# Weighted one-hots from PSUM and addresses ahead of the first sum, in the gather passes of a four-layer graph network

## The edit

The weights `exd` stay in SBUF, and ScalarE copies them once more, to a PSUM tile `ps_e`, from which VectorE now reads them for the product into `Em`; the product waits for that copy too (semaphore `exe`). The new tile takes a bank, and `ps_y` and `ps_d` now share one; waits keep their users apart. The addresses of the four additions are computed in registers before the first of them, and ahead of the waits of the batch. `accT`, the gathers and TensorE's products are as before.

```diff
--- before.py
+++ after.py
@@ -1049,13 +1049,15 @@
         Em = sm("Em", [P, 2, 4, H, NBD])
         ps_t = pm("pst", [P, 4, P])
         ps_s = pm("pss", [P, HC, 4, P])
-        ps_d = pm("psd", [P, 4, C])
+        bank = pm("psdy", [P, 512])
+        ps_d = bank[:, 0:4 * C].rearrange("p (u c) -> p u c", u=4)
+        ps_y = bank[:, 256:256 + 3 * NBD].rearrange("p (v n) -> p v n", v=3)
+        ps_e = pm("pse", [P, 4, H])
         ps_g = [pm(f"psg{i}", [P, 4, 3, NBD]) for i in range(2)]
         ps_x = pm("psx", [P, 4, S2, HC, GT])
-        ps_y = pm("psy", [P, 3, NBD])
         with ExitStack() as rs:
             rings = [rs.enter_context(nc.semaphore(f"{tag}_ring{r}")) for r in range(RING)]
-            names = ("zero clear turn row ctl peak group A adst drop keep spread sel R scale D dc lx dx exd hot E agg take grow "
+            names = ("zero clear turn row ctl peak group A adst drop keep spread sel R scale D dc lx dx exd exe hot E agg take grow "
                      + " ".join(f"oh{r}" for r in range(ROWS)))
             with phase(nc, tag + "m", names, rings) as (block, s):
                 oh_s = [s[f"oh{r}"] for r in range(ROWS)]
@@ -1133,6 +1135,10 @@
                             else:
                                 act.wait_ge(s["D"], x + 1)
                                 act.activation(exd[:, x % 3], ps_d[:, :, :], ACT.Exp).then_inc(s["exd"], 1)
+                            act.wait_ge(s["exd"], x + 1)
+                            if x >= 1:
+                                act.wait_ge(s["E"], x)
+                            act.activation(ps_e[:, :, :], exd[:, x % 3], ACT.Copy).then_inc(s["exe"], 1)
 
                 @block.tensor
                 def _(pe):
@@ -1157,6 +1163,8 @@
                                 pe.wait_ge(s["R"], c // PER + 1)
                             if c >= 1:
                                 pe.wait_ge(s["exd" if S2 == 1 else "dc"], c)
+                            if c % PER == 0 and c >= 2 * PER:
+                                pe.wait_ge(s["grow"], c // PER - 1)
                             for u in range(4):
                                 mm = pe.matmul(ps_d[:, u, :], stack[:, c % ROWS, u, :],
                                                R[:, c // PER % 2, (c % PER) * 4 + u, :], start=True, stop=True)
@@ -1203,6 +1211,7 @@
                             if (e + 1) % PER == 0 and (e + 1) // PER < NG:
                                 g = (e + 1) // PER
                                 pe.wait_ge(s["spread"], g)
+                                pe.wait_ge(s["exd" if S2 == 1 else "dc"], c + 1)
                                 if g >= 2:
                                     pe.wait_ge(s["grow"], g - 1)
                                 if H > 1:
@@ -1246,20 +1255,24 @@
                         f = c - 3
                         if 0 <= f < NBT:
                             four = dve.value_load(quads[0:1, f:f + 1], min_val=0, max_val=2 ** 31 - 1)
-                            at = [((four >> (8 * u) if u else four) & 255).with_bounds(min_val=0, max_val=DB - 1) for u in range(4)]
+                            at = [dve.compute_val(((four >> (8 * u) if u else four) & 255).with_bounds(min_val=0, max_val=DB - 1))
+                                  for u in range(4)]
+                            places = [accT[:, :, bass.ds(at[u], 1), :] for u in range(4)]
+                            for here in places:
+                                dve.lower_ap(here)
                             if f % PER == 0 and f >= PER:
                                 g = f // PER
                                 dve.wait_ge(s["take"], f * 4)
                                 dve.wait_ge(s["scale"], g)
-                                here = accT[:, :, bass.ds(at[0], 1), :]
+                                dve.wait_ge(s["exd" if S2 == 1 else "dc"], f + PER)
+                                here = places[0]
                                 by = ps_y[:, :, :] if H > 1 else ps_y[:, 0:1, :].broadcast_to([P, 3, NBD])
                                 dve.tensor_tensor(here, by.unsqueeze(2), here, ALU.mult).then_inc(s["grow"], 1)
                                 dve.wait_ge(s["grow"], g)
                             dve.wait_ge(s["agg"], f + 1)
                             if f == 0:
                                 dve.wait_ge(s["clear"], 1)
-                            for u in range(4):
-                                here = accT[:, :, bass.ds(at[u], 1), :]
+                            for u, here in enumerate(places):
                                 if f or u:
                                     dve.wait_ge(s["take"], f * 4 + u)
                                 dve.tensor_tensor(here, ps_g[f % 2][:, u].unsqueeze(2), here, ALU.add).then_inc(s["take"], 1)
@@ -1283,13 +1296,14 @@
                                                   kl[:, g * GT:(g + 1) * GT].unsqueeze(2).broadcast_to([P, GT, NBD]),
                                                   ALU.is_equal).then_inc(s["hot"], 1)
                             dve.wait_ge(s["exd"], c + 1)
+                            dve.wait_ge(s["exe"], c + 1)
                             dve.wait_ge(s["hot"], h0 + c // PER + 1)
                             if c >= 2:
                                 dve.wait_ge(s["agg"], c - 1)
                             dve.tensor_tensor(Em[:, c % 2],
                                               hot[:, c // PER % 2, (c % PER) * 4:(c % PER) * 4 + 4].unsqueeze(2)
                                               .broadcast_to([P, 4, H, NBD]),
-                                              exd[:, c % 3].unsqueeze(3).broadcast_to([P, 4, H, NBD]),
+                                              ps_e[:, :, :].unsqueeze(3).broadcast_to([P, 4, H, NBD]),
                                               ALU.mult).then_inc(s["E"], 1)
                         if 0 <= b < NBT and b % PER == PER - 1:
                             g = b // PER
```

## What the kernel has to compute

```python
# first layer
scores = h_src @ a_s + h_tgt @ a_t
mx = jnp.maximum(jax.ops.segment_max(scores, tgt, num_segments=N), -1000000000.0)
ex = jnp.exp(scores - mx[tgt])
se = jax.ops.segment_sum(ex, tgt, num_segments=N)
agg = jax.ops.segment_sum(h_src * (ex / (se[tgt] + 1e-10))[:, None], tgt, num_segments=N)
# third layer, 8 heads of 32
e = a_src[src] + a_dst[dst]
e = jnp.where(e > 0, e, NEG_SLOPE * e)
ex = jnp.exp(e - jax.ops.segment_max(e, dst, num_segments=N)[dst])
denom = jax.ops.segment_sum(ex, dst, num_segments=N)
out = jax.ops.segment_sum(h[src] * (ex / denom[dst])[:, :, None], dst, num_segments=N)
# the second layer is an attention with three rounds; the fourth a product with a rotation matrix
```

## Where the time went without the edit

| | us |
|---|---|
| median of 3 runs (lowest to highest) | 7110.98 (7107.94 to 7120.33) |
| the profiled execution's own time | 7118.27 |
| its span | 7116.5 |
| busy: PE / DVE / ACT / POOL | 4316.4 / 5146.7 / 1186.1 / 4288.2 |
| L1069 gathers into `hg`, 992, busy | 1014.1 |
| L1265 additions to `accT`, 992, busy | 255.0 |
| L1289 products into `Em`, 248, busy | 187.3 |

### One profiled run, no edit

How to read it: one execution, slowest core, us unless ns; L and a number is a source line. 1 busy time by engine, 2 the same in 40 slices (tenths; PEclk the granted TensorE clock), 3 DMA queues, 4 the chain that set the end, 5 groups by cost and what they waited for, 6 DMA issues and landing times. The chain is left out here.

```text
span 7116.5 us, 179398 instructions
## 1 busy us (share of the span) xinstructions
PE 4316.4 (61%) x60555; PEld 3474.0 (49%) x60555; DVE 5146.7 (72%) x12108; ACT 1186.1 (17%) x2828; POOL 4288.2 (60%) x3974
## 2 busy tenths in 40 slices
PE   0000288885425554788887788886888875355541
PEld 0000166663214443677775677764777754233321
DVE  6999877776535556678774687865787855588877
ACT  0000022220011110122220122210222211222210
POOL 5888777776357760477760677741777720677720
PEclk9999999996555556999998999998999987555555
DMA  1000000001044441677722677614777500444420
GB/s 30 1 4 1 1 1 1 1 1 27 10 102 131 131 118 41 195 216 209 211 71 79 194 218 208 193 34 124 209 214 210 149 19 28 96 112 110 111 58 18
DMA packets 708570, 691.60 MB, mean 97 GB/s; under 512 B 234981, under 2 KB 589355, under 8 KB 708165
## 3 DMA queue, kind: packets, MB, share of 16 engines
q0 software_dynamic: 227328, 446.06, 22.8%
q1 hardware_dynamic: 480846, 240.51, 12.2%
HBM read 766.03 MB, written 77.58 MB: 119 GB/s over the span
## 5 line engine op out<-in xcount | busy, mean ns | idle before, releaser
L1671 POOL DMA_INDIRECT kvring<-kvtab,oth x1776 | 1800.9, 1014 | 821.4 <-issue 436.4
L1069 POOL DMA_INDIRECT e_hg<-htab,oth_d x992 | 1014.1, 1022 | 820.4 <-issue 764.1
L1722 PE MATMUL ea_pss<-ea_qb,ea_kT 128*128 128x128 f32 x7104 | 1016.5, 276 | 0.0
L1722 PEld LDWEIGHTS ea_pss<-ea_qb,ea_kT 128*128 128x128 f32 x7104 | 942.5, 193 | 16.0
L1766 ACT ACTIVATE ea_kT<-ea_pst 128x512 f32<-128x512 f32 x888 | 482.1, 595 | 1832.7 <-PE ea_pst L1710 1832.7
L1792 DVE TENSOR_TENSOR acc<-ea_psg,acc 128x64 f32 x1776 | 399.3, 225 | 426.6 <-PE ea_psg L1733 345.4
L1710 PE MATMUL ea_pst<-ident,kvring 128*128 128x128 f32 x3552 | 485.4, 280 | 306.8 <-DMA kvring<-kvtab,oth 304.7
L241 POOL DMA_INDIRECT steps<-or_rec,or_rplacei x392 | 566.5, 1445 | 135.7 <-issue 135.7
L1806 DVE TENSOR_REDUCE ea_sc<-ea_pss 128x64 f32<-128x1024 f32 x444 | 540.6, 1218 | 46.9 <-PE ea_pss L1722 46.9
L1710 PEld LDWEIGHTS ea_pst<-ident,kvring 128*128 128x128 f32 x3552 | 384.1, 141 | 380.6 <-DMA kvring<-kvtab,oth 217.4
L1834 DVE TENSOR_TENSOR ea_mix<-ea_hot,ea_psg 128x1024 f32<-128x1024 f32 (+1 forms) x444 | 542.2, 1221 | 0.1
(11 more groups left out here) (506 smaller groups left out, 8321.2 us busy)
## 6 DMA issues: line engine op xcount, KB each, us to landing
ea_qb<-qtab SPq DMA_DIRECT2D x1776, 64.0 KB
qtab<-at_qst SPq DMA_DIRECT2D x75, 512.0 KB, 3.3
kvring<-kvtab,oth POOLq DMA_INDIRECT x1776
e_stack<-ohtab SPq DMA_DIRECT2D x744, 32.0 KB
kvtab<-at_kvst SPq DMA_DIRECT2D x75, 256.0 KB, 2.7
e_hg<-htab,oth_d POOLq DMA_INDIRECT x992
ea_mk<-mtab SPq DMA_DIRECT2D x444, 3.0 KB
htab<-Hd SPq DMA_DIRECT2D x2, 3200.0 KB, 11.7
```

What stands on the lines that cost most here:

```text
L1069: pool.indirect_dma_start(out=hg[:, b % RING, u, :], out_offset=None, in_=htab, in_offset=bass.IndirectOffsetOnAxis(ap=oth[:, b * 4 + u:b ...
L1671: pool.indirect_dma_start(out=kv[:, b % R, u, :], out_offset=None, in_=kvtab, in_offset=bass.IndirectOffsetOnAxis(ap=oth[:, b * QB + u:b * ...
L1722: mm = pe.matmul(ps_s[r % 2][:, u, k * 2 * HN:(k + 1) * 2 * HN], kT[:, r % 2, u, k, :], qb[:, r, u, :], start=False, stop=True, skip_group ...
```

## Measured

The edit hardly moved the run time (-0.22%).

| | before | after |
|---|---|---|
| median (lowest to highest), us | 7109.29 (7104.29 to 7120.33) | 7096.03 (7093.7 to 7099.59) |
| span of the profiled execution, us | 7116.5 | 7092.4 |
| passes of the first layer, first to last addition to `accT`, us | 2077.2 to 2684.9: 607.7 | 2071.8 to 2676.0: 604.2 |
| passes of the third layer, the same, us | 6148.1 to 6868.6: 720.5 | 6139.9 to 6845.8: 705.9 |

The ratio is 0.9978, with a 95% interval of 0.997 to 0.9987: faster, by 13 us, a sixth of what was forecast, and outside the range. The interval leaves open whether the gain is over 0.2%. In the two profiled executions the third layer's passes are 14.6 us shorter and the first layer's 3.5; these two executions differ by 24 us in all, more than the medians do, so such differences are good to some 10 us. The third layer still handles 68 batches in the 400 us looked at.

The account below looks back on a forecast made before the run. It took VectorE (5.88 us a batch), with GpSimd close behind (5.54), to bound the third layer. Saving 0.68 us over 118 batches gives 80 us; with 0 to 5 us from the first layer and 5 us booked against: 7033 us, range 7005 to 7075.

Parts of the forecast that it names:

- The third layer's passes are held by VectorE; the first layer's by GpSimd: Third layer: VectorE sets the pace at 5.88 us a batch; first layer: GpSimd is the limit, 0 to 5 us gained.
- The 0.29 us between the sums is address arithmetic after the wait; 0.75 us a batch are freed: Third layer's four sums: arithmetic done under the 1.22 us reduction frees about 0.75 us a batch, VectorE at 5.13 us.
- Two SBUF operands of the product slow the gathers: Third layer's product: its SBUF operands hold GpSimd up, a gather's issue taking 1099 ns against 956 ns in the first layer.
- GpSimd at 5.54 us a batch: Third layer: GpSimd works almost as long as VectorE, 5.54 us a batch, and should fall to 5.03 us.
- ScalarE's copies and the added waits fall into slack; I book 5 us: ScalarE's copies and the added waits cost little; 5 us booked for them and the start and end of the passes.
- The shared bank's order may put about 0.3 us into each third-layer step while the gap between sums stays, 7145 us: Way to a slower kernel: shared-bank ordering and extra ScalarE copy add about 0.3 us a third-layer step; slower had chance 0.03.
- 5.2 us a batch: Third layer's expected pace with VectorE and GpSimd both at about 5.1 us: 0.68 us saved over 118 steady batches, 80 us.

## Afterwards

### Why the prediction was wrong

The forecast was 7033 us, about 80 us saved; measured were 7096 us, 13 us saved. The main cause is the waits that came with the shared PSUM bank, behind ScalarE's order of work: VectorE waits 2.27 us in every fourth step of the third layer before it scales `accT`, behind two ScalarE copies that have nothing to do with it. Put into the kernel before by themselves, the shared bank and its waits made it 75 us slower (7187 us). On top of the addresses computed ahead they cost 44 us (7052 us without them, 7096 us with them, the weights in SBUF both times). With one ScalarE copy moved ahead of the two long ones, the changed kernel took 7046 us, and then banks of their own were no faster than the shared one (7041 and 7038 us, weights in SBUF). So 44 of the 63 us that the forecast missed are these waits. The other 19 lie in the addresses, which alone gave 60 us instead of 80, and in the faster gathers, which gave nothing that the runs could show.

- **"The third layer's passes are held by VectorE; the first layer's by GpSimd": right.** In the profiled executions the third layer's passes gave 14.6 us, the first layer's 3.5, within the 0 to 5 us that were forecast for it.
- **"The 0.29 us between the sums is address arithmetic after the wait; 0.75 us a batch are freed": right.** With the arithmetic ahead, the idle time before the sums fell from 62.2 to 12.2 us in 68 batches, 0.735 us each. With the shared bank's waits in place this part is worth 90 us (7185.5 to 7096.0 us), 0.73 us times 123 batches. Added to the kernel before by itself it gave 60 us (7052 us). Two new waits took part of the rest: 9.2 us in 400 for ScalarE's copy of `ps_d`, and 4.1 us before the scaling, where the arithmetic ends a little later than the reduction above it. Moving ScalarE's copy ahead gave 11 us more (7041 us).
- **"Two SBUF operands of the product slow the gathers": right, but worth nothing measurable.** With the product's weights read from PSUM the issue of a gather took 948 to 965 ns in five versions, from SBUF 1011 to 1106 ns in eight, the kernel before among them; four pairs differ in this alone. The Trainium skill says the same (SBUF — State Buffer, section "Who interferes with whom"): a VectorE instruction with two SBUF inputs contends with a GpSimd instruction that reads SBUF, through a shared read interface. By that rule the traces agree, as the gather reads its row numbers `oth_d` from SBUF. The step that failed is the next one, that GpSimd at 5.54 us a batch would hold the passes if it were not made faster too. None of the four pairs shows a gain, PSUM first: 7185.5 and 7187.2 us, 7096.0 and 7095.7 us, 7043.0 and 7042.5 us, 7046.2 and 7037.9 us. The 5.54 us were not a fixed need: when VectorE ran faster, a gather beside SBUF weights took 1.049 us and GpSimd 4 x (1.049 + 0.30) = 5.4 us a batch, level with VectorE in the same window. Why the gather became shorter is not shown.
- **"ScalarE's copies and the added waits fall into slack; I book 5 us": wrong, and the step that decided it.** The copies themselves did (the kernel with the shared bank loses as much without the copy to PSUM, 7187 us, as with it, 7186 us); the waits did not. The forecast did not ask what ScalarE does just then. `ps_d` of the last batch of a group is copied in the one step in four in which ScalarE also copies `R` for the next group, twice 1.25 us. In the kernel before, VectorE needed that copy only after the scaling and four additions, just late enough not to wait. The new semaphore moved the need ahead of them. What it measured: 38.6 us of waiting in 68 batches, 0.57 us each, which takes back most of the 0.735 us; in time, 44 us where 5 were booked.
- **"The shared bank's order may put about 0.3 us into each third-layer step while the gap between sums stays, 7145 us", the forecast's way to a slower kernel: a real mechanism at half its size.** The kernel with the shared bank and the gaps kept took 7187 us, 0.62 us a batch. The forecast gave a slower outcome a chance of 0.03, and did not price the case that came, in which the waits and the closed gaps stand together.
- **"5.2 us a batch": 0.13 us short even without those waits.** With ScalarE's order mended the changed kernel took 7046 us and the batch 5.33 us. In 74 batches VectorE sits idle 4.2 us before the scaling and 11.1 us before the product (6.6 of them for the copy to PSUM), where the kernel before has 0.0 and 1.5: 0.19 us a batch that the forecast did not have, against the 0.735 us freed. The part before the scaling is there with the addresses alone too, so it is the arithmetic's and not the bank's.

Sharing a bank needs such waits at all because, as the Trainium skill states (PSUM — Partial Sum Buffer, section "PSUM bank collisions raise a hardware error"), two engines must not access one bank on the same 32 partitions at the same time, even at other addresses. No run here tried it without the waits.

Every version with the addresses ahead and ScalarE's copy first took 7038 to 7046 us, the same within the intervals, except the one with `ps_y` beside the sums (7062 us). The simplest of them keeps the banks and the SBUF weights of the kernel before (7041 us). It beats the changed kernel by 55 us.

### What to carry to other kernels

A wait that is added for a shared buffer is not costed by whether its semaphore is usually set, but by where the instruction that sets it stands in its engine's queue, and what long instructions stand ahead of it in that very step. Address arithmetic on a sequencer belongs ahead of a chain of dependent short operations: here it cost 0.29 us after nearly every wait in the chain, and next to nothing under the 1.22 us instruction before it, except for 0.2 us in the steps where it ended later than that instruction. Making an engine's work shorter pays only if that engine holds somebody; an engine that is busy without a break behind a deep ring may hold nobody.

### What the runs showed of the hardware that was not expected

- Four dependent additions of 256 ns each run in 1.13 us, which leaves about 0.03 us between them, though each waits for the semaphore of the one before it. The 0.29 us gaps were register arithmetic, not the semaphore: the dependent pair with its address ready stood 0.04 us apart before the change already.
- The mean issue time of a gather beside a product from SBUF differs between kernels whose product has the same shape and time (1221 to 1230 ns): 1011 ns at 6.42 us a batch, 1099 at 5.86, 1106 at 5.73, 1082 at 5.41 and 1049 at 5.29. It doesn't follow the pace in one direction, and what sets it is open. It can't be carried from one version to another as a fixed cost.
- The second layer's stages, which no version changed, took up to some 15 us more or less from kernel to kernel: from the last addition of the first layer to the first gather of the third, 3391.6 us in the run with the addresses alone and 3407.2 us in the one with `ps_y` beside the sums. Why is open; it blurs what the spans say of effects under about 10 us, and is why the passes are compared by themselves here.
